# Low-rank products one group later in a software pipeline of matrix products

## What was changed

TensorE's steady order becomes `main(g)`, `ranks(g)`, `finish(g - 1)`, and `main` goes through the chunks of the contraction on the outside and both output halves inside, with the waits for each chunk in between (as the first group did before). VectorE's steady order becomes the low part of x of g + 1, the mask of g, the residual of g - 2, the split of z1 of g; ScalarE's gelu is also that of g - 2. Buffers stay as many as they were. The bias of the layer is now added to the condition rows once on VectorE and split into high and low (8 bias rows for a group, formerly 10), and the first loads come in another order, one more group ahead. Hunks that only rename semaphores or drop the tiles of the old bias rows are left out.

```diff
@@ -21,12 +21,11 @@
 X_LEN, V_LEN, U_LEN = C * N, C * NQ * QR, NQ * D
 IN_LEN = X_LEN + V_LEN + U_LEN
 
-COND_ROWS = 2 * QB
-BIAS_ROWS = COND_ROWS + 2
+BIAS_ROWS = 2 * QB
 EARLY = 4
 PIECES = {"x0": (0, N), "x1": (N, N), "v": (X_LEN, V_LEN), "u": (X_LEN + V_LEN, U_LEN)}
 WARM_UP = 13
-LOOKAHEAD = 4
+LOOKAHEAD = 5
 YBUFS = 3
 
 
...
@@ -159,11 +152,11 @@
             def load(g):
                 sp.dma_start(raw[:, g * IN_LEN:(g + 1) * IN_LEN], packed[g]).then_inc(landed[g], 16)
 
-            def load_cond_rows(g):
-                for half, src in enumerate((f32(cond_hi[:, :]), cond_lo[:, :])):
+            def load_bias_rows(g):
+                for half in range(2):
                     at = QR + half * QB
                     sp.dma_start(f32(flat(u_lo_bias[g % 2][at:at + QB, :, :])),
-                                 src[QB * g:QB * (g + 1), :]).then_inc(bias_rows[g % 2], 16)
+                                 f32(bias_hl[QB * g:QB * (g + 1), half, :])).then_inc(bias_rows[g % 2], 16)
 
             def store(g):
                 sp.wait_ge(added, g + 1)
...
@@ -173,32 +166,29 @@
                 load_piece(0, f"x{c}")
                 sp.dma_start(w_raw[:, c, :], wT[:, c, :]).then_inc(w_landed[c], 16)
             load_piece(0, "v")
+            for g in (1, 2):
+                for piece in ("x0", "x1", "v"):
+                    load_piece(g, piece)
             sp.dma_start(cond_sb[:, :], cond).then_inc(cond_landed, 16)
-            sp.dma_start(fc_sb[:, :], fc_bias[None, :].to_broadcast([2, D])).then_inc(fc_landed, 16)
-            for piece in ("x0", "x1", "v"):
-                load_piece(1, piece)
+            sp.dma_start(fc_sb[:, :], fc_bias[None, :].to_broadcast([G * QB, D])).then_inc(fc_landed, 16)
             for g in range(2):
                 load_piece(g, "u")
-            for piece in ("x0", "x1", "v"):
-                load_piece(2, piece)
-            sp.wait_ge(fc_hl_ready, 1)
-            sp.wait_ge(cond_hi_ready, 1)
-            sp.wait_ge(cond_lo_ready, 1)
+            sp.wait_ge(bias_lo_ready, 1)
             for g in range(2):
-                sp.dma_start(f32(u_lo_bias[g][QR + COND_ROWS:QR + BIAS_ROWS, :, :]),
-                             f32(fc_hl[:, :]).unsqueeze(1).to_broadcast([2, NQ, D])).then_inc(fc_rows, 16)
-                load_cond_rows(g)
+                load_bias_rows(g)
             for piece in ("x0", "x1", "v"):
                 load_piece(3, piece)
             for g in (2, 3):
                 load_piece(g, "u")
+            for g in range(EARLY, LOOKAHEAD):
+                load(g)
 
             for g in range(G - 2):
                 if EARLY <= g + LOOKAHEAD < G:
                     load(g + LOOKAHEAD)
                 if g + 2 < G:
                     sp.wait_ge(y_done, g + 1)
-                    load_cond_rows(g + 2)
+                    load_bias_rows(g + 2)
                 store(g)
 
             for o in range(C):
...
@@ -254,7 +237,7 @@
             def split_x_last(g):
                 pool.wait_ge(x_hi_ready, x_hi_count(g, 1))
                 nc.gpsimd.tensor_tensor(x_lo[g % 2][:, 1, :], x_of(g)[:, N:2 * N],
-                                        f32(x_hi[g % 2][:, 1, :]), ALU.subtract).then_inc(x_lo_ready[1], 1)
+                                        f32(x_hi[g % 2][:, 1, :]), ALU.subtract).then_inc(x_lo_last_ready, 1)
 
             for c in range(C):
                 pool.wait_ge(w_hi_ready, c + 1)
...
@@ -262,18 +245,21 @@
                                         ALU.subtract).then_inc(w_lo_ready, 1)
             split_v(0)
             split_v(1)
-            split_u(0)
-            split_u(1)
             split_x_last(2)
             split_v(2)
+            split_u(0)
             split_x_last(3)
             split_v(3)
+            split_u(1)
+            split_x_last(4)
+            split_v(4)
             split_u(2)
-            for g in range(3, G):
-                if g + 1 < G:
-                    split_x_last(g + 1)
-                    split_v(g + 1)
+            split_u(3)
+            for g in range(4, LAST):
+                split_x_last(g + 1)
+                split_v(g + 1)
                 split_u(g)
+            split_u(LAST)
 
         @block.scalar
         def _(act):
...
@@ -333,32 +319,34 @@
             split_x_chunk(0, 1)
             split_w(1)
             split_v(0)
-            act.wait_ge(fc_landed, 16)
-            act.wait_ge(fc_keep_ready, 1)
-            nc.scalar.mul(fc_part[:, :], fc_sb[:, :], fc_keep[:, 0:1]).then_inc(fc_part_ready, 1)
             split_x(1)
             split_v(1)
-            split_u(0)
-            round_z1(0)
-            split_u(1)
             split_x(2)
             split_v(2)
-            round_z1(1)
+            round_z1(0)
+            split_u(0)
             split_x(3)
             split_v(3)
+            round_z1(1)
+            split_u(1)
             gelu(0)
+            round_z1(2)
+            split_x(4)
+            split_v(4)
+            gelu(1)
             split_u(2)
-            round_z1(2)
-            gelu(1)
+            round_z1(3)
             split_u(3)
-            for g in range(3, G):
-                if g < LAST:
-                    split_x(g + 1)
-                    split_v(g + 1)
+            for g in range(4, LAST):
+                split_x(g + 1)
+                split_v(g + 1)
+                gelu(g - 2)
+                split_u(g)
                 round_z1(g)
-                gelu(g - 1)
-                if g < LAST:
-                    split_u(g + 1)
+            round_z1(LAST)
+            gelu(LAST - 2)
+            split_u(LAST)
+            gelu(LAST - 1)
 
             for n, (q, o) in enumerate(LAST_PARTS):
                 act.wait_ge(y_part_done, n + 1)
...
@@ -414,35 +402,42 @@
             nc.vector.tensor_copy(x_hi[0][:, 0, :], x_of(0)[:, 0:N]).then_inc(first_x_hi, 1)
             split_x_chunk(0, 0)
             split_x_chunk(0, 1)
-            dve.wait_ge(cond_landed, 16)
-            nc.vector.tensor_copy(cond_hi[:, :], cond_sb[:, :]).then_inc(cond_hi_ready, 1)
-            dve.wait_ge(cond_hi_ready, 1)
-            nc.vector.tensor_tensor(cond_lo[:, :], cond_sb[:, :], f32(cond_hi[:, :]),
-                                    ALU.subtract).then_inc(cond_lo_ready, 1)
-            dve.wait_ge(fc_part_ready, 1)
-            nc.vector.tensor_tensor(fc_hl[:, :], fc_sb[:, :], f32(fc_part[:, :]),
-                                    ALU.subtract).then_inc(fc_hl_ready, 1)
             for c in range(C):
                 split_x_chunk(1, c)
             dve.wait_ge(mask_ready, 1)
             mask_z1(0)
+            split_x_chunk(2, 0)
+            dve.wait_ge(cond_landed, 16)
+            dve.wait_ge(fc_landed, 16)
+            nc.vector.tensor_tensor(bias[:, :].rearrange("p (q d) -> p q d", q=NQ),
+                                    cond_sb[:, :].rearrange("p (q d) -> p q d", q=NQ),
+                                    fc_sb[:, :].unsqueeze(1).to_broadcast([G * QB, NQ, D]),
+                                    ALU.add).then_inc(bias_ready, 1)
+            dve.wait_ge(bias_ready, 1)
+            nc.vector.tensor_copy(bias_hl[:, 0, :], bias[:, :]).then_inc(bias_hi_ready, 1)
+            dve.wait_ge(bias_hi_ready, 1)
+            nc.vector.tensor_tensor(bias_hl[:, 1, :], bias[:, :], f32(bias_hl[:, 0, :]),
+                                    ALU.subtract).then_inc(bias_lo_ready, 1)
             split_z1(0)
             mask_z1(1)
+            split_x_chunk(3, 0)
             split_z1(1)
-            split_x_chunk(2, 0)
-            split_x_chunk(3, 0)
             add_residual(0)
             mask_z1(2)
+            split_x_chunk(4, 0)
             split_z1(2)
             add_residual(1)
-            for g in range(3, G - 1):
+            mask_z1(3)
+            split_z1(3)
+            for g in range(4, LAST):
+                split_x_chunk(g + 1, 0)
                 mask_z1(g)
-                split_x_chunk(g + 1, 0)
+                add_residual(g - 2)
                 split_z1(g)
-                add_residual(g - 1)
             mask_z1(LAST)
             split_z1(LAST)
-            add_chunks(G - 2)
+            add_residual(LAST - 2)
+            add_chunks(LAST - 1)
 
             for n, (q, o) in enumerate(LAST_PARTS):
                 dve.wait_ge(gelu_part_done, n + 1)
...
@@ -451,10 +446,16 @@
 
         @block.tensor
         def _(pe):
+            def wait_x_lo(g, c):
+                if c == 1 and g >= 2:
+                    pe.wait_ge(x_lo_last_ready, g - 1)
+                else:
+                    pe.wait_ge(x_lo_ready[c], g + 1)
+
             def ranks(g):
 
                 for c in range(C):
-                    pe.wait_ge(x_lo_ready[c], g + 1)
+                    wait_x_lo(g, c)
                 pe.wait_ge(v_lo_ready, g + 1)
                 if g >= 2:
                     pe.wait_ge(z1_split, g - 1)
...
@@ -489,25 +490,22 @@
 
             def main(g):
                 wait_py(g)
-                for o in range(C):
```

(60 more changed lines are left out.)

## What the kernel has to compute

```python
z1 = einsum('bfi,bir->bfr', x, s) / 256
z  = einsum('bfr,bor->bfo', z1, s) / 16
y  = einsum('bfi,oi->bfo', x, W) + fc_bias + z + cond[:, None, :]
out = x + gelu(y)
```

## The kernel as it stood

| what | value |
|---|---|
| median of three runs | 91.51 us (90.88 to 91.76) |
| profiled execution's own time | 91.23 us |
| its span in the profile | 89.5 us |
| TensorE busy | 80.5 us (90%) |
| VectorE busy | 75.1 us (84%) |
| ScalarE busy | 67.3 us (75%) |
| GpSimd busy | 59.0 us (66%) |
| granted TensorE clock | 0.997 of full speed |

### Profiler output for the unedited kernel

How to read it: one execution, slowest core, us unless ns; L and a number is a source line. 1 busy time by engine, 2 the same in 40 slices (tenths; PEclk the granted TensorE clock), 3 DMA queues, 4 the chain that set the end, 5 groups by cost and what they waited for, 6 DMA issues and landing times.

```text
span 89.5 us, 1451 instructions
## 1 busy us (share of the span) xinstructions
PE 80.5 (90%) x473; PEld 69.9 (78%) x473; DVE 75.1 (84%) x95; ACT 67.3 (75%) x107; POOL 59.0 (66%) x62
## 2 busy tenths in 40 slices
PE   4899399699898999999999999999999999799930
PEld 3486288589786898898989898989898989489920
DVE  2538965837999999999999999999999999996940
ACT  6247798584998797988879879897979798828420
POOL 4637479384087888778795969595959595990000
PEclk9999999999999999999999999999999999999998
DMA  1899934996999798989897989898988970505174
GB/s 27 241 266 329 314 123 120 315 401 268 278 386 299 302 326 345 322 340 298 317 286 304 333 320 325 324 322 297 321 319 281 345 293 11 239 3 234 62 258 156
DMA packets 7560, 23.84 MB, mean 266 GB/s; under 512 B 950, under 2 KB 2240, under 8 KB 7552
## 3 DMA queue, kind: packets, MB, share of 16 engines
q1 hardware_dynamic: 7552, 23.74, 75.8%
HBM read 15.08 MB, written 8.39 MB: 262 GB/s over the span
## 4 chain that ended last, share of the span: by engine, by line
PE 61%; DMA 9%; SPq 8%; ACT 6%; POOL 5%; DVE 5%; issue 3%; ACTq 0%
PE py L477 35%; PE pz L468 12%; PE py L520 6%; PE py L515 6%; DMA cond_sb<-cond 5%; DMA raw<-packed 4%; POOL x_lo L256 3%; SPq L165 3%; POOL v_hl L246 3%; SPq L156 2%; ACT x_hi L310 2%; SPq L188 2%; ACT py L330 2%; DVE raw L379 1%; DVE cond_lo L420 1%
## 5 line engine op out<-in xcount | busy, mean ns | idle before, releaser
L256 POOL TENSOR_TENSOR x_lo<-raw,x_hi 128x512 fp32r<-128x512 f32 x14 | 18.1, 1290 | 15.5 <-ACT x_hi L310 14.0
L477 PE MATMUL py<-x_hi,w_hi 128*128 128x512 f32 (+1 forms) x68 | 26.0, 388 | 0.4 <-ACT w_hi L285 0.4
L477 PE MATMUL py<-x_lo,w_hi 128*128 128x512 f32 (+1 forms) x68 | 25.9, 386 | 0.0
L477 PE MATMUL py<-x_hi,w_lo 128*128 128x512 f32 (+1 forms) x68 | 25.6, 382 | 0.0
L374 DVE TENSOR_TENSOR x_lo<-raw,x_hi 128x512 fp32r<-128x512 f32 x18 | 21.2, 1182 | 1.7 <-ACT x_hi L299 1.5
L251 POOL TENSOR_TENSOR u_lo_bias<-raw,u_hi 64x512 fp32r<-64x512 f32 x16 | 20.5, 1284 | 0.9 <-ACT u_hi L317 0.9
L468 PE MATMUL pz<-x_hi,v_hl 128*128 128x256 f32 x64 | 16.3, 288 | 3.4 <-POOL v_hl L246 2.5
L379 DVE TENSOR_TENSOR raw<-py,raw 128x1024 f32<-128x1024 f32 x14 | 17.1, 1225 | 2.1 <-ACT py L330 1.6
L246 POOL TENSOR_TENSOR v_hl<-raw,v_hl 128x256 fp32r<-128x256 f32 x16 | 17.5, 1095 | 1.7 <-ACT v_hl L294 1.7
L468 PEld LDWEIGHTS pz<-x_hi,v_hl 128*128 128x128 f32 x64 | 12.1, 190 | 5.3 <-DVE x_lo L374 2.9
L468 PE MATMUL pz<-x_lo,v_hl 128*128 128x256 f32 x64 | 16.0, 283 | 0.0
(11 more groups left out here) (39 smaller groups left out, 78.7 us busy)
## 6 DMA issues: line engine op xcount, KB each, us to landing
raw<-packed SPq DMA_DIRECT2D x12, 896.0 KB, 7.1
outT<-raw SPq DMA_DIRECT2D x14, 512.0 KB, 4.2
raw<-packed SPq DMA_DIRECT2D x12, 256.0 KB, 4.2
raw<-packed SPq DMA_DIRECT2D x4, 128.0 KB, 4.3
outT<-raw SPq DMA_DIRECT2D x2, 256.0 KB, 2.9
outT<-raw SPq DMA_DIRECT2D x4, 128.0 KB, 2.1
w_raw<-wT SPq DMA_DIRECT2D x2, 128.0 KB, 3.4
u_lo_bias<-cond_hi SPq DMA_DIRECT2D x16, 8.0 KB
```

Of the source, the lines that this page charges most:

```text
L256: nc.gpsimd.tensor_tensor(x_lo[g % 2][:, 1, :], x_of(g)[:, N:2 * N], f32(x_hi[g % 2][:, 1, :]), ALU.subtract).then_inc(x_lo_ready[1], 1)
L477: return nc.tensor.matmul(y, w[:, c, o * P:(o + 1) * P], x[g % 2][:, c, cols], start=(c, n) == (0, 0), stop=False, skip_group_check=True)
```

## Measured

Run time went up by 25.8%.

The changed kernel took 115.97 us (median of four, 114.61 to 118.78), beside 91.58 us for the kernel before: a ratio of 1.258, with a 95% interval of 1.244 to 1.271. The profiled execution took 115.4 us, of which the profile spans 113.6 us. The prediction was 103.5 us, with a range of 100 to 106.5.

A forecast was written before the change was run, and what follows sets the result against it. TensorE was taken to set the pace, now held up by a new loop over three output buffers. From 91.5 us, plus 12.5 for the loop, minus 2 at the start, plus 1.5 at the end: 103.5 us, range 100 to 106.5.

The forecast's parts named there:

- a loop through main product, rank products, mask and residual: Steady state: main(g + 1) waits for VectorE's residual of g - 2, behind the mask; 1.35 us per group, 12.1 us in all.
- earlier loads and the chunk-wise main products fill waits: Start: they fill waits such as that behind the v split at 26.25, for an estimated gain of 2 us.
- a gain of 2 us: Start of the kernel: time estimated to be saved by earlier loads and chunk-wise main products, taken off the sum.
- the first wait of the loop: At main(5), where the new loop over three output buffers first acts: TensorE stands still for about 1.35 us.
- the wait at main(14): Last wait of the loop, whose gap ranks(14) partly fills: about 0.4 us more.
- the late x and v of the last group: End: ranks(15) needs x and v, split only after ranks(13) and its rounding; 1.5 us more.
- The rival that ended not slower: Gelu and residual keep ahead, loop costs 0.2 us a group, about 91.5 us; chances 0.03 faster, 0.03 within 1%.

## Looking back

### Why the prediction was wrong

**Main cause.** The change made TensorE's lag one group longer (`finish(g - 1)`, the low-rank products, now follows `main(g)` and `ranks(g)`, the main and the rank products) and left the programs of VectorE and ScalarE in an order that does not fit it. With those two orders shifted and nothing else, the kernel took 101.2 us instead of 116.0, and 13.5 of the 24.1 us of added span were gone in the profiled execution (span 100.1 instead of 113.6 us), and 15.0 in the two shortest (98.6); a group took 4.66 us again instead of 5.89. In the steady state TensorE's new order and its three output buffers are thus not what costs. The second cause is a wait in the load queue: with all early loads ahead of it as well, the time fell to 97.8 us. With the last groups reordered too it was 95.9 us, 2.8% over the kernel before (interval 1.6% to 4.0%); in its profile 5.1 us of added span are left (94.6 against 89.5 us; the shortest of the four executions had 92.9), and no run assigns them to a cause.

**The direction and the loop: right.** The prediction named a loop through main product, rank products, mask and residual, at 6.0 us a group, with 1.35 us of idle TensorE in each. Measured were 5.89 us, and 1.23 us over the 4.66 of before. Over the 8 groups from main(5), the main product of group 5, to main(13) that is 9.9 us against 10.8 by the prediction. What it left out is that this is not the only loop: with the residual ahead of the mask alone, a group still took 5.30 us, held by a loop through ScalarE's rounding, high parts and gelu.

**The start: wrong, and with it the range.** The step that failed is "earlier loads and the chunk-wise main products fill waits" for "a gain of 2 us". Together with the first wait of the loop it made a gain of 0.65 us up to main(5). Measured was a loss of 9.3 us: main(5) started at 41.83 us instead of 34.45, with 1.9 us more of older work still to do. Of it 2.3 us are that first wait. The loads named, of groups 1 and 2, do come earlier. Those of group 3 and after come later. The condition and the bias, now issued behind six more transfers, had landed at 12.4 us (the condition at 7.3 before), and the bias was split on VectorE by 16.06; the queue waits for it before all further loads. The DMA moved 2 GB/s from 13 to 18 us, ScalarE waited 7.88 us for group 3, and in its program the rounding of z1 of an older group stood behind. With only the loads of group 3 put ahead of the queue's wait, the next load took over the wait on ScalarE (3.21 us), and 1.6 us came back at main(5). With all of them ahead (and the orders shifted), main(5) started 4.1 us earlier than with the orders shifted alone.

**The clock was not in the sum.** After 5.06 us of idle TensorE the granted clock from 25 to 30 us was 0.50, the lower of its two levels (1.2 GHz), and a pair of main matmuls took 1.05 us where it later took 0.62. The Trainium skill, "TensorE: Matmul & The Clock Gate", section "What's actually happening", says that inactivity throttles the array's clock and activity releases it; the trace agrees, with the fall behind the idle stretch and 1.00 again from 40 to 90 us, though TensorE still waited about 1.0 us at each group there. What this slow stretch cost is not shown: up to main(5) the chain that ended last runs through ScalarE and VectorE, and not through these products.

**The end: too small.** The prediction put 0.4 us for the wait at main(14) and 1.5 us for the late x and v of the last group. Measured were 5.0 us. Start of `ranks(15)`, kernel before and changed kernel:

```profile
78.46 0.36 PE L468 MATMUL pz<-x_hi,v_hl 128*128 128x256 f32 x1 [0.69 <-POOL v_hl L246]
...
98.70 0.36 PE L469 MATMUL pz<-x_hi,v_hl 128*128 128x256 f32 x1 [2.15 <-POOL v_hl L229]
```

The wait for x and v grew by 1.5 us, just as predicted. What the sum left out came behind it. The products there ran at the lower clock: the eight starts from 98.70 to 100.35 took 1.65 us, where they take 0.95 us at full clock. And the last low-rank products waited 0.5 us for the high and 0.8 us for the low part of u, whose buffer is free only after `finish(13)`, which the new order puts behind `ranks(15)` and the second half of main(14). Shifting the orders brought back 2.2 us of the end. Putting `finish(13)` and the gelu of group 13 earlier took 1.9 us off the median time, of which about 1 us is left in the two traces without the gain in clock.

**The rival that ended not slower** (the loop at 0.2 us a group) was rightly given little: the loop cost 1.23.

**What stays open.** At the start 3.4 us remain with the orders shifted and all early loads ahead of the queue's wait. In that trace `finish(0)` starts at 17.5 us, behind the bias split on VectorE, and its low part waits for the bias rows until 18.9; the kernel before splits its bias before it begins on group 1. The chain that ended last goes through the split and these rows, and further on through main(4) at a lower clock (4.01 us, where main(5) took 2.75), but no run moved the split. Nor was anything tried for the 1.7 us that remain at the end, where VectorE's program, with the residual of group 13 behind the split of z1 of group 15, holds the last main products.

### What to carry to other kernels

When one engine's products are moved a group later, write down each buffer's whole loop through all engines, in their program order, before costing it: in this kernel the new lag was free in the steady state only once the programs of both helpers were shifted with it, and repairing VectorE's alone uncovered a second loop of 5.30 us in place of 5.89. Look at the load queue as a program too: a wait in it holds all the loads behind it, and a stage that then waits for one load holds work of older groups that is ready. When a wait is removed, look for the next load or buffer behind it before promising the whole gain.

### What the runs showed of the hardware that was not expected

In these traces subtractions on VectorE with both inputs in SBUF changed their duration with what GpSimd did beside them. The low part of x, always 128 x 512, took 0.69 us or up to 2.9. Timeline of the changed kernel:

```profile
36.15 1.28 POOL L234 TENSOR_TENSOR u_lo_bias<-raw,u_hi 64x512 fp32r<-64x512 f32 x1 [2.08 <-ACT u_hi L303]
...
37.06 2.87 DVE L362 TENSOR_TENSOR x_lo<-raw,x_hi 128x512 fp32r<-128x512 f32 x1 [0.72 <-ACT x_hi L296]
...
37.39 1.28 POOL L239 TENSOR_TENSOR x_lo<-raw,x_hi 128x512 fp32r<-128x512 f32 x1
...
38.64 0.73 POOL L229 TENSOR_TENSOR v_hl<-raw,v_hl 128x256 fp32r<-128x256 f32 x1
```

VectorE's operation began during one of GpSimd's and ended 0.56 us after the third in a row (38.64 + 0.73 = 39.37, against 39.93). It lies on the chain that ended last, ahead of main(5), so some of the loss at the start is this wait. With the residual put ahead of the mask, VectorE began about 0.05 us before GpSimd in the steady groups looked at: then it took 0.69 us and GpSimd's 1.80 instead of 1.29. VectorE's operations with an input in PSUM (mask, residual) kept to 0.7 and 1.2 us throughout. The Trainium skill, "SBUF — State Buffer", section "Who interferes with whom", says that a VectorE instruction with two SBUF inputs contends with a GpSimd one that reads SBUF. This trace agrees, and adds that VectorE may be passed over by several operations when they follow each other without a pause. The subtraction of its bias split took 3.59 us beside three such operations, 1.66 beside one, and 1.67 where GpSimd paused for 0.1 us after the first.
